# A selective-scan block with a ternary feed-forward on eight cores: the order of work around the changes of chunk

### Which function is being tuned?

```python
def mamba(x, win, wconv, bconv, wx, wdt, bdt, Alog, Dp, wout):
    u, z = split(x @ win.T, 2)                      # 1024 -> 2048 + 2048
    u = silu(causal_depthwise_conv4(u, wconv) + bconv)
    dt, Bm, Cm = split(u @ wx.T, [64, 80])          # 64 + 16 + 16
    delta = softplus(dt @ wdt.T + bdt)
    dA = exp(delta[..., None] * -exp(Alog))         # 16 states
    dBu = (delta * u)[..., None] * Bm[:, :, None, :]
    h_t = dA_t * h_(t-1) + dBu_t;  y_t = sum_n h_t C_t
    return ((y + u * Dp) * silu(z)) @ wout.T
xn = layernorm(x)
s = concat(mamba_f(xn), flip(mamba_b(flip(xn)))) @ wproj.T + bproj
Wq = clip(round(W / (mean(abs(W)) + 1e-5)), -1, 1)  # W1, W2: 4096 x 1024
g = silu(relu(xn @ Wq1.T + b1) @ Wq2.T + b2)
out = x + s * g                                     # x: 8 x 2048 x 1024
```

### What was edited?

The sweeps pause in the steps 15, 31 and 47. From step 3 on (before: 5) the slot "1" holds a sweep, and from step 33 on a step has a fifth slot, "1b". No background units are planned in the steps 15 and 16. `ev` has a third buffer, laid over `lnst` (which becomes a part of a new tensor `misc`, with `cw`), with a third semaphore. The backward slabs are cast one at a time, in 32 steps, and not four at a time in 8. The diff:

```diff
--- before.py
+++ after.py
@@ -30,6 +30,7 @@
 SPCAP = 25.0
 NQ = 56
 FARAWAY = 1e36
+CAST_AT = [s for s in range(18, 60) if 1 < s % NET < NET - 1][:2 * NET]
 YB, MU, MC, MB = 4, 5, 6, 7
@@ -301,6 +302,8 @@
                 while stores:
                     put("store", *stores.pop(0))
             post()
+            if s in (NET - 1, NET):
+                return
             if len(u_tiles(s)) == 2 or not (jd is None or jd == 2 * NCH - 1 or g in (0, 3)):
                 return
             state["unit"] = next(unit_it)
@@ -346,9 +349,9 @@
 
         def sweep(slot, on):
             what = sweep_next[0]
-            if not on or what is None:
+            if not on or what is None or self.s in (NET - 1, 2 * NET - 1, 3 * NET - 1):
                 return
-            if what[0] == "total" and (act_evacs or state["unit"] not in (None, "end", 1, 4)):
+            if what[0] == "total" and (slot == "1b" or act_evacs or state["unit"] not in (None, "end", 1, 4)):
                 return
             self.sweep[self.s, slot].append(what)
             if what[0] == "abs":
@@ -388,9 +391,10 @@
             group(1)
             flush("1")
             evacs("1")
-            sweep("1", s > 4)
+            sweep("1", s > 2)
             background(1)
             evacs("1b")
+            sweep("1b", s > 2 * NET)
             group(2)
             background(2)
             evacs("2")
@@ -491,7 +495,7 @@
         ld_B, ld_D, ld_C = sems("ld_B", 5), sems("ld_D", 2), sems("ld_C", 5)
         st_y = sems("st_y", 2)
         ld_q, st_q = sems("ld_q", 3), sems("st_q", 2)
-        st_ev = sems("st_ev", 2)
+        st_ev = sems("st_ev", 3)
         ld_gx, st_out = sems("ld_gx", 3), sems("st_out", 3)
 
         ld_half = st_diag[0:4]
@@ -526,12 +530,11 @@
         ident = sb("ident", P)
         onesf = sb("onesf", P, F32)
         A_sb = sb("A_sb", 2 * NET * NS, F32)
-        cw = sb("cw", 2 * NET * 5, F32)
         cb = sb("cb", 4 * NET, F32)
         bcols = sb("bcols_s", NFT + 2 * NKD, F32)
         cst = sb("cst", 16, F32)
         cb2 = sb("cb2", 2 * NET, F32)
-        lnst = sb("lnst", 48 + 32 + 48, F32)
+        misc = sb("misc", 128 + 2 * NET * 5, F32)
         gacc = sb("gacc", 72, F32)
         ps = ctx.enter_context(nc.psum_tensor("ps", [P, 8 * TC], F32))
@@ -540,6 +543,8 @@
         pst = arena[:, 0:3 * TC]
         gst = arena[:, 3 * TC:6 * TC]
         xo = arena[:, 6 * TC:12 * TC].bitcast(F32)
+        lnst = misc[:, 0:128]
+        cw = misc[:, 128:128 + 2 * NET * 5]
         mv = lnst[:, 48:80]
         bT = gacc[:, 0:4 * NS]
@@ -610,6 +615,13 @@
 
         def acar_sl(s):
             return acar[:, s % 2 * NS:s % 2 * NS + NS]
+
+        def ev_sl(n):
+            return misc[:, 0:TC // 2].bitcast(BF16) if n % 3 == 2 else ev[:, n % 3 * TC:(n % 3 + 1) * TC]
+
+        def ev_stored(e, n):
+
+            e.wait_ge(st_ev[n % 3], 16 * (n // 3 + 1))
 
         def q_sl(i):
             o = q_place(i) * D
@@ -1171,17 +1183,17 @@
                     complete(act, *unit)
                     if what in ("wp", "ffn2"):
                         n = plan.ev_no[unit]
-                        if n >= 2:
-                            act.wait_ge(st_ev[n % 2], 16 * (n // 2))
+                        if n >= 3:
+                            ev_stored(act, n - 3)
                     if what == "wp":
-                        op = act.activation(out=ring(ev, n, 2), in_=bank(MB), func=AF.Copy)
+                        op = act.activation(out=ev_sl(n), in_=bank(MB), func=AF.Copy)
                     elif what == "ffn1":
                         c, ft = v
                         op = act.activation(out=ring(big, ft, NFT), in_=bank(MB), func=AF.Relu,
                                             bias=bcols[:, ft:ft + 1])
                     elif what == "ffn2":
                         c, dm = v
-                        op = act.activation(out=ring(ev, n, 2), in_=bank(MB), func=AF.Silu,
+                        op = act.activation(out=ev_sl(n), in_=bank(MB), func=AF.Silu,
                                             bias=bcols[:, NFT + dm:NFT + dm + 1])
                     else:
                         dm = v[0]
@@ -1293,6 +1305,7 @@
                 keep_carry(G0 + 1)
                 decay(G0 + 2, 1)
                 evac(s, "1b")
+                sweep(s, "1b")
                 for a in us:
                     put_u(a)
                 if jd == 2 * NCH - 1:
@@ -1671,13 +1684,13 @@
                 G0 = s * NG
                 more = s + 1 < NSTEP
                 drip(G0)
-                if 18 <= s < 42 and s % 3 == 0:
-                    m = (s - 18) // 3
+                if s in CAST_AT:
+                    m = CAST_AT.index(s)
                     pool.dma_start(
-                        out=winq[1][4 * m:4 * m + 4].rearrange("k p d -> (k p d)")
+                        out=winq[1][m:m + 1].rearrange("k p d -> (k p d)")
                         .rearrange("(r c) -> r c", c=4 * D),
-                        in_=dr["win_sl_b"][4 * m:4 * m + 4].rearrange("k p d -> (k p d)")
-                        .rearrange("(r c) -> r c", c=4 * D)).then_inc(st_cast[m], 16)
+                        in_=dr["win_sl_b"][m:m + 1].rearrange("k p d -> (k p d)")
+                        .rearrange("(r c) -> r c", c=4 * D)).then_inc(st_cast[m // 4], 16)
                 times_c(G0 - 1)
                 times_b(G0 + 2)
                 drip(G0 + 1)
@@ -1733,7 +1746,7 @@
                     k = WPOS[("u", NET + xt) if xt < NET else ("z", xt - NET)]
                     sp.wait_ge(st_win[k % 3], 16 * slab_turn(k))
                 else:
-                    sp.wait_ge(st_cast[xt // 4], 16)
+                    sp.wait_ge(st_cast[xt // 4], 64)
                 sp.dma_start(out=win_sl(i), in_=winq[half, xt]).then_inc(ld_win[i % 3], 16)
 
             def load_diagc(a):
@@ -1865,8 +1878,8 @@
                         complete(sp, "ffn2" if k0 == "w2" else "out", c0, x0)
                     if kind == "out":
                         if c == 3:
-                            sp.wait_ge(st_ev[0], 512)
-                            sp.wait_ge(st_ev[1], 512)
+                            for n in range(61, 64):
+                                ev_stored(sp, n)
                         src = wp_scr[x_]
                     else:
                         m = 8 * (x_ // 2) + 7 if kind == "w1" else 32 + 4 * x_ + 3
@@ -1889,18 +1902,18 @@
                         _, h_, et, hf = unit
                         sp.dma_start(out=wp_scr[4 * hf:4 * hf + 4, :, h_ * NET + et, :]
                                      .transpose([1, 0, 2]),
-                                     in_=ring(ev, n, 2).rearrange("p (m f) -> p m f", m=4)) \
-                            .then_inc(st_ev[n % 2], 16)
+                                     in_=ev_sl(n).rearrange("p (m f) -> p m f", m=4)) \
+                            .then_inc(st_ev[n % 3], 16)
                     else:
                         _, c, dm = unit
-                        sp.dma_start(out=g_scr[c, dm], in_=ring(ev, n, 2)).then_inc(st_ev[n % 2], 16)
+                        sp.dma_start(out=g_scr[c, dm], in_=ev_sl(n)).then_inc(st_ev[n % 3], 16)
 
             def units(s, g):
                 for what, *v in plan.units[s, g]:
                     if what == "load":
                         c, dm, n = v
                         k = plan.ev_no["ffn2", c, dm]
-                        sp.wait_ge(st_ev[k % 2], 16 * (k // 2 + 1))
+                        ev_stored(sp, k)
                         if n >= 3:
                             sp.wait_ge(st_out[n % 3], 16 * (n // 3))
                         sp.dma_start(out=ring(gst, n, 3), in_=g_scr[c, dm]).then_inc(ld_gx[n % 3], 16)
```

### What did one profiled run look like?

The page is one execution under the profiler, slowest core; times in us unless marked ns, Lnnn a source line. Parts: engine busy times, 40 slices in busy tenths (PEclk is TensorE's granted clock), DMA queues, the critical chain, the costliest instruction groups (busy, mean ns, idle before and its releaser), DMA issues.

```text
span 3008.1 us, 55199 instructions; the slowest of 8 cores (2974.2 to 3008.1 us)
## 1 busy us (share of the span) xinstructions
PE 2428.4 (81%) x14504; PEld 1170.7 (39%) x14504; DVE 2821.2 (94%) x2037; ACT 2519.4 (84%) x4340; POOL 2374.5 (79%) x1746
## 2 busy tenths in 40 slices
PE   7566786888877787778888888888888888888887
PEld 3233333434433343334443444444444434443443
DVE  5998996999979999899999999999999999999996
ACT  3688997999989999889988899888998887676672
POOL 2578886887768888799988888888888888777773
PEclk9778998999998888899999999999999999898998
DMA  9859878776775655732344322432242343744334
GB/s 210 205 138 191 184 153 172 165 164 164 192 162 153 154 148 152 181 102 87 95 97 136 97 88 89 139 99 96 88 130 95 101 158 106 197 144 157 126 124 144
DMA packets 358989, 419.73 MB, mean 140 GB/s; under 512 B 104992, under 2 KB 279456, under 8 KB 347168
## 3 DMA queue, kind: packets, MB, share of 16 engines
q1 hardware_dynamic: 334944, 380.90, 44.3%
q0 software_dynamic: 22736, 34.90, 8.1%
q10 hardware_dynamic: 1008, 0.40, 0.1%
HBM read 381.49 MB, written 77.91 MB: 153 GB/s over the span
## 4 chain that ended last, share of the span: by engine, by line
PE 29%; ACT 27%; issue 14%; DVE 13%; SPq 6%; DMA 5%; POOL 5%; ACTq 1%; DVEq 0%; POOLq 0%
DVE hb L1394 9%; ACT ps L1158 8%; PE ps L699 8%; PE ps L828 5%; ACT hb L1158 5%; PE ps L854 3%; PE ps L865 3%; POOL hb L1643 3%; DVE hb L1405 2%; ACT L1158 2%; PE ps L786 2%; PE ps L880 2%; ACT L1057 2%; POOL hb L1619 2%; PE ps L729 1%
## 5 line engine op out<-in xcount | busy, mean ns | idle before, releaser
L1643 POOL TENSOR_TENSOR hb<-hb,Csl 128x1024 bf16<-128x1024 bf16 x512 | 1086.5, 2122 | 426.5 <-DVE hb L1405 403.1
L1394 DVE TENSOR_TENSOR_SCAN hb<-ps,hb 128x1024 bf16<-128x1024 f32 x512 | 1168.2, 2282 | 28.8 <-ACT ps L1158 26.1
L1394 DVE TENSOR_TENSOR_SCAN hb<-hb,ps 128x1024 bf16<-128x1024 bf16 x512 | 1157.6, 2261 | 19.8 <-PE ps L794 12.7
L1619 POOL TENSOR_TENSOR hb<-du,Bsl 128x1024 bf16<-128x1024 bf16 x512 | 1087.0, 2123 | 16.6 <-DMA Bsl<-bc_scr 10.0
L1158 ACT ACTIVATE ps<-delta,A_sb 128x512 f32<-128x512 bf16 x1024 | 660.2, 677 | 91.2 <-DVE hb L1394 90.2
L1158 ACT ACTIVATE hb<-delta,A_sb 128x512 bf16<-128x512 bf16 x1024 | 680.9, 715 | 56.8 <-PE ps L828 54.4
L828 PE MATMUL ps<-hb,ident 128*128 128x512 bf16 x2048 | 552.7, 394 | 191.8 <-POOL hb L1643 187.3
L699 PE MATMUL ps<-xn,win 128*128 128x512 bf16 x1920 | 495.8, 405 | 19.2 <-ACT duT L1092 18.3
L786 PE MATMUL ps<-Bsl,duT 128*128 128x128 bf16 x4096 | 333.3, 228 | 173.0 <-DVE hb L1394 156.5
L1405 DVE TENSOR_TENSOR hb<-hb,Csl 128x1024 bf16<-128x1024 bf16 x512 | 354.6, 693 | 49.8 <-ACT hcar L1166 48.8
L786 PEld LDWEIGHTS ps<-Bsl,duT 128*128 128x128 bf16 x4096 | 262.4, 102 | 311.2 <-issue 278.1
(11 more groups left out here) (109 smaller groups left out, 2516.8 us busy)
## 6 DMA issues: line engine op xcount, KB each, us to landing
win<-winq SPq DMA_DIRECT2D x208, 256.0 KB, 3.0
arena<-w1t_sl SPq DMA_DIRECT2D x64, 512.0 KB, 6.8
slab<-w1q SPq DMA_DIRECT2D x32, 1024.0 KB, 4.9
arena<-w2t_sl SPq DMA_DIRECT2D x64, 512.0 KB, 5.3
slab<-w2q SPq DMA_DIRECT2D x32, 1024.0 KB, 5.2
slab<-wp_scr SPq DMA_DIRECT2D x24, 1024.0 KB, 5.4
Csl<-bc_scr SPq DMA_DIRECT2D x32, 512.0 KB, 7.8
y_scr<-yb SPq DMA_DIRECT2D x128, 128.0 KB, 2.1
```

Of the source, the lines that this page charges most:

```text
L1394: dve.tensor_tensor_scan(out=h, data0=d0, data1=d1, initial=0.0, op0=ALU.mult, op1=ALU.add).then_inc(scanned, 1)
L1619: pool.tensor_mul(out=hb_half(G, 1).rearrange("p (n t) -> p n t", n=2), in0=ring(du, s, 2).unsqueeze(1).broadcast_to([P, 2, TC]), in1=bcas ...
L1643: pool.tensor_mul(out=hb_half(G, 0), in0=hb_half(G, 0), in1=ring5(Csl, q)[:, 0:1024]).then_inc(pc_done, 1)
```

### What were the times without the change?

| | |
|---|---|
| time, median of 3 runs | 3052.87 us (3025.33 to 3160.4) |
| profiled execution, its own time | 3009.65 us |
| its span, slowest core | 3008.1 us (cores 2974.2 to 3008.1) |
| VectorE busy | 2821.2 us, 94% |
| ScalarE busy | 2519.4 us, 84% |
| TensorE busy | 2428.4 us, 81% |
| GpSimd busy | 2374.5 us, 79% |

### Faster or slower?

New time over old: 0.9938, so faster.

The changed kernel takes 3007.31 us (median of 22 runs, 2990.36 to 3129.47) against 3021.65 us for the kernel before in the same series (22 runs, 3011.77 to 3192.22). The ratio is 0.9938, with a 95% interval of 0.9914 to 0.9961: 0.6% less time, which is clear of the measurement's uncertainty and far from 2%. Both medians include executions in which the cores of a die ran at a lower clock; the ratio leaves these out. The profiled execution took 2997.99 us.

What follows compares the result with a forecast made beforehand. VectorE was taken to set the pace once the sweeps end. Gains of 17, 9, 3 and 4 us (33) minus 6 gave 27 us less, from 3052.87 to 3026 us, set lower to 3018 us; range 2980 to 3055 us.

Steps and rivals of the forecast that it cites:

- The kernel is held by VectorE once the sweeps are over, and the changes of chunk hold 55 us of its idle time: From 1320 to 2600 us VectorE is busy 1273.65 of 1280 us; it idles 26.5, 20.5 and 8.4 us at the changes.
- 17 us at the first change, by the third buffer and the missing products: At 420 to 540 us, 17 of VectorE's 26.5 us idle time are won as ScalarE's store waits mostly go.
- 9 us at the second change, by the pause: At 800 to 910 us, 9 of 20.5 us idle are won; pausing removes two thirds of 15.2 us load waits.
- 3 us at the third change, a small case of the same: At 1200 to 1265 us, 3 of VectorE's 8.4 us idle time are won, as at the second change.
- The sync queue's work, which the forecast expected to stay: At the changes of chunk, the sync queue's own work and the new B and C row loads stay; no separate size.
- The fifth slot costs 17 us of ScalarE's time, of which all but 6 come back: In steps 33 to 46, about 14 more sweeps cost some 17 us; some 6 us are not given back.
- 6 instead of 4 between and ahead of them: Between the changes of chunk, the third buffer was to win 4 us more.

### Why was the prediction right, and where a step missed?

Stretches run from the gate of one step (VectorE's product yb<-ps,zb, one in each step, run early in the next) to that of another, as medians over the eight cores of one profiled execution.

The main cause of the measured outcome is that idle time at the first two changes of chunk is gone. From the gate of step 13 to that of step 17 the kernel took 107.2 us and now takes 93.3 us, because ScalarE no longer waits for the stores of its two evacuation buffers (21.4 us on the slowest core, 13.5 us in the median of the cores, now at most 1.2 us). From the gate of step 28 to that of step 32 it took 108.7 us and now takes 95.7 us, as ScalarE's wait for the sweeps' loads fell from 13.6 to 0.5 us by the single casts and the pause. The first of the two brought as much as the whole change in the timed runs: with the third buffer and the steps without products (and the sweeps from step 3 on), and neither pause, fifth slot nor single casts, the ratio was 0.9937 (0.9917 to 0.9958), that of the whole change 0.9938 (0.9914 to 0.9961). In the profiled executions it brought 10.6 of the 19.0 us. The third buffer alone, with the rest of the change in place but products in the steps 15 and 16, made the kernel 10 us faster (2997.53 to 2987.05 us, one series). What the change wins at the second change of chunk, 13.0 us, it pays back in the steps after it, 14.5 us up to gate 50.

The forecast was 3018 us, 27 us less than before by its sum; measured were 3007.31 us against 3021.65 us, 19 us less in the profile (gate to gate 2837.7 to 2818.7). Time and direction were right; the gain was 8 us smaller than the sum said. That the time came so close owes something to luck. It was reckoned from 3052.87 us, the median of three runs of which one took 3160.4 us, and then set lower than the sum; the same 27 us taken from 3021.65 us give 2995 us. Step by step:

- *The kernel is held by VectorE once the sweeps are over, and the changes of chunk hold 55 us of its idle time.* Right: from gate 50 to gate 127 both kernels take the same within 2.1 us, and on the slowest core of each kernel VectorE's idle time fell from 26 to 12 us at the first change and from 21 to 13 us at the second.
- *17 us at the first change, by the third buffer and the missing products.* Right in kind, a little high: 13.9 us. These two alone, with the sweeps from step 3 on, brought 9.7 us (107.2 to 97.5). With both undone and the rest kept the stretch took 102.3 us; the 5 us that this leaves to the pause and the rest are no more than the profiles of two kernels differed by there that are the same up to step 17 (107.2 and 112.5 us). Of the missing products' share nothing is kept: with products in the two steps the first change is 6 us slower, the second and the steps up to 45 together 8 us faster, and the whole takes the same 2818.7 us. They were moved, not removed.
- *9 us at the second change, by the pause.* The size was low (13.0 us), and a second cause was missed. The forecast doesn't speak of the casts. One cast of four slabs fell in step 30, and with single casts alone the stretch went from 108.7 to 99.9 us. The pause brought about as much: without it, and all else as changed, the stretch took 102.9 us, with it 95.7 us. The products put off from steps 15 and 16 took some of this back: with them in place the stretch took 91.2 us.
- *3 us at the third change, a small case of the same.* This step failed: nothing was won, and the stretch became 3.2 us longer, which is little for one profile, but its steps show two large effects. From gate 47 to gate 48, where the sweeps pause, it took 21.4 us and before 26.7, so the pause works. From gate 45 to gate 46, one step ahead of it, it took 32.1 us and before 21.4. Step 46 has five sweeps. With no pause, and so only three sweeps left for step 46, the same step took 23.9 us, all sweeps were over with it, and the whole stretch took 108.1 us instead of 116.9. (With the pause they last up to step 49, in the kernel before up to step 50.) The single casts put a cast in step 46, too, but alone they left this step at 21.4 us. The sync queue's work, which the forecast expected to stay, is what a sweep runs into there. The longest pieces of the chain of waits of the changed kernel from 1190 to 1222 us (start, us, what):

```profile
1182.64 7.91 SPq L1827
...
1195.12 6.14 SPq L1966
1201.36 6.27 DMA arena<-w2t_sl
...
1210.26 1.28 ACT L1196
1211.55 0.70 ACT misc L1196
...
1212.38 3.57 PE ps L877 x8
```

  The sync queue takes 7.91 us to issue one row store of the new B diagonal (5.5 us after the cast of this step, which was issued at 1177.1 us) and 6.14 us for the store of a piece of the sweep; only then the next piece is loaded, 6.27 us. ScalarE waits 7.9 us for it, VectorE 6.8 us behind ScalarE:

```profile
ACT arena L1219 <- DMA arena<-w2t_sl: 11.7, 2, 7.9
...
DVE hb L1418 <- ACT hcar L1178: 10.7, 2, 6.8
```

- *The fifth slot costs 17 us of ScalarE's time, of which all but 6 come back.* The term was sized too low. From gate 32 to gate 45 the changed kernel takes 11.3 us more, and the stretch behind it gives nothing back but adds 3.2. Some 4 of the 11.3 us are the products put off from steps 15 and 16, which land in steps 33 and 34 (with them in place the stretch took 287.6 us, not 291.4). Most of a fifth slot's cost does come back where the sweeps end ahead of the third change: without the pause, five slots against four took 12.1 us more in that stretch and 7.7 us less in the next. With the pause they last into it, up to step 49.

So 14 us instead of 17, 13 instead of 9, 6 instead of 4 between and ahead of them, and a loss of 14 instead of a gain of 3 and a loss of 6: the errors cancel in part and leave 8 us of the forecast 27 missing (19.0 us from gate to gate). The pause and the fifth slot together brought nothing that can be measured: without both the kernel took 2817.0 us from gate to gate, with both 2818.7 us. Whether it would be a little faster without them is open, since the two were not timed in one series.

### What carries over to other kernels?

A pause that takes work off a crowded stretch moves it, and the bill comes where the work lands: ask of each unit that is put off in which step it ends up, and whether the engine that does it has time to spare there. The time of one stretch and the time of the whole can tell different things of the same edit: the third buffer showed 3 us in its stretch of one profile and 10 us in the timed runs, so both belong in the comparison, and an unchanged stretch shows how far one profile can be off. Large background transfers are worth cutting into pieces, even when their bytes in all and their deadline stay the same: here eight casts of 1 MB became 32 of 256 KB, and the kernel took 0.3% less time.

### What did the runs show of the hardware?

A cast of 1 MB on GpSimd's queue slows the issuing on the sync queue, even far from the changes of chunk. In the kernel before, two of the casts issue at 622.90 and 690.5 us. Queue of the sync engine after each (start, us, what):

```profile
627.84 0.32 SPq L1820 DMA_DIRECT2D y_scr<-yb  x1
629.13 5.47 SPq L1890 DMA_DIRECT2D wp_scr<-ev  x1
634.69 0.46 SPq L1953 DMA_DIRECT2D w1q<-arena  x1
```

```profile
696.45 2.85 SPq L1820 DMA_DIRECT2D y_scr<-yb  x1
```

The same two stores issue in 0.32 and 0.37 us otherwise (medians of 580 to 791 us). Behind the first of these casts the DMA engines are nearly full, a share of 0.93 from 616 to 640 us against 0.68 in the mean from 580 to 791 us; with single casts the same window has 0.68 (core 5 of the kernel before, core 1 with single casts; the last two columns are DMA share and GB/s):

```profile
616.00:640.00 24.00, 19.69 (x133) 9.84 (x131) 22.55 (x17) 23.94 (x42) 21.64 (x19) 1.00 0.93 198
```

```profile
616.00:640.00 24.00, 20.28 (x127) 9.76 (x124) 22.72 (x16) 23.94 (x43) 20.80 (x17) 1.00 0.68 164
```

Each of the 24 casts of the steps 21, 24 and 27, three on each core, is followed 5.8 to 8.2 us later by an issue of over 1.5 us. Counted over the steps 19 to 28 of the two traces, 119 issues of the sync queue on each core: before, 3 to 7 of them took over 1.5 us, 60.9 us in all (median of the cores); with single casts alone none did on seven cores and two on the eighth, 46.0 us in all. The pair of kernels with the third buffer shows the same, 4 to 7 against 1 to 3 such issues. Away from the changes this costs nothing, the stretch from 17 to 28 took 256.8 and 256.5 us. In step 30 it does: 31.0 us from gate 29 to gate 30 with the large cast, 23.5 us with the small one. That the sweep's loads stand behind the slow issues in the queue there is a reading of the waits and was not tried by itself. The Trainium skill says on the page "DMA: Bandwidth & Descriptors", section "Issuing engines are not separate DMA queues", that transfers started by the sync, scalar or GpSimd engine run on the same 16 DMA engines and interleave, and that the time to initiate one is usually small relative to the transfer. The first half fits these rows. So does the second in the usual case, 0.37 us beside the 5.0 and 7.2 us (medians in the changed kernel) in which loads of 512 KB land. Behind a cast of 1 MB the measurement decides: one such issue took 5.47 us. Why an issue waits was not tested; that the DMA engines are full at that time is one possible cause.

The stores of single rows of 1 KB into the diagonal of `dg_scr` are followed by such long issues too, with single casts as well: 12 to 16 issues of over 1.5 us on each core from gate 28 to gate 32 in both kernels. Whether these stores cause them was not tried, and no run here touched them.
